# A conditioned transformer block: the order of the lead-in's loads, fillers, first scores and first turned maxima

**Profiler page.** One profiled execution on the slowest core, in us unless ns is written; L12 is line 12 of the kernel. 1 busy time (PEld: TensorE's weight loads), 2 busy tenths in 40 slices (PEclk: granted clock), 3 DMA queues, 4 the chain that ended last, 5 costly groups with the idle time before them and its releaser, 6 DMA issues.

```text
span 151.4 us, 4962 instructions
## 1 busy us (share of the span) xinstructions
PE 145.8 (96%) x1942; PEld 117.2 (77%) x1942; DVE 96.6 (64%) x276; ACT 88.3 (58%) x209; POOL 85.8 (57%) x243
## 2 busy tenths in 40 slices
PE   7999799999999999999999999999999999999992
PEld 2666688778878887788887878877788988988882
DVE  6778788768868889888887986854352553111102
ACT  3157677676697468459557656758843562462250
POOL 7536850945786881872863856477659777412110
PEclk9999999999999999999999999999999999999999
DMA  4995252152130158100100000000001011110111
GB/s 100 217 243 161 76 157 76 24 164 82 27 80 17 29 140 174 29 7 0 31 2 13 19 4 0 6 0 4 0 0 41 4 39 39 43 41 0 39 39 39
DMA packets 12008, 8.35 MB, mean 55 GB/s; under 512 B 1145, under 2 KB 11186, under 8 KB 11986
## 3 DMA queue, kind: packets, MB, share of 16 engines
q1 hardware_dynamic: 11810, 7.86, 19.7%
q10 hardware_dynamic: 176, 0.18, 0.6%
HBM read 6.23 MB, written 1.20 MB: 49 GB/s over the span
## 4 chain that ended last, share of the span: by engine, by line
PE 90%; POOL 3%; ACT 2%; DVE 2%; issue 1%; POOLq 0%
PE upper L1263 13%; PE lower L953 10%; PE upper L962 9%; PE upper L939 8%; PE upper L929 6%; PE lower L1014 6%; PE upper L1014 6%; PE upper L896 3%; PE upper L969 3%; PE lower L990 3%; PE upper L1006 2%; PE upper L946 2%; PE lower L979 2%; PE lower L921 2%; PE lower L903 2%; PE upper L1007 2%
## 5 line engine op out<-in xcount | busy, mean ns | idle before, releaser
L545 ACT ACTIVATE ex<-lower 128x1024 f32<-128x1024 f32 x32 | 31.0, 1021 | 25.0 <-PE lower L953 25.0
L754 DVE TENSOR_REDUCE nm<-upper 128x4 f32<-128x512 f32 x30 | 19.4, 686 | 7.0 <-PE upper L946 7.0
L1263 PE MATMUL upper<-w,hg 128*128 128x144 f32 (+2 forms) x160 | 21.3, 286 | 0.0
L1263 PEld LDWEIGHTS upper<-w,hg 128*128 128x128 f32 (+2 forms) x160 | 20.2, 190 | 0.6
L399 POOL TENSOR_TENSOR km<-kt,few 128x768 f32<-128x768 f32 x6 | 8.8, 1469 | 17.0 <-ACT kt L567 17.0
L760 DVE TENSOR_REDUCE nm<-upper 128x8 f32<-128x1024 f32 x15 | 18.2, 1215 | 0.0
L594 ACT ACTIVATE hg<-lower 128x256 f32<-128x256 f32 (+1 forms) x21 | 7.9, 382 | 16.9 <-PE lower L1015 16.7
L962 PE MATMUL upper<-ex,vp 128*32 128x128 f32 x512 | 17.3, 276 | 0.0
L953 PE MATMUL lower<-qa,km 32*128 32x128 f32 x384 | 14.5, 278 | 0.8 <-DVE qa L768 0.8
L864 DVE TENSOR_TENSOR fr<-upper,gates 128x144 f32<-128x144 f32 x16 | 4.7, 306 | 16.3 <-PE upper L1263 16.2
L962 PEld LDWEIGHTS upper<-ex,vp 128*32 128x32 f32 x512 | 13.0, 109 | 2.1 <-issue 0.3
(11 more groups left out here) (163 smaller groups left out, 342.1 us busy)
## 6 DMA issues: line engine op xcount, KB each, us to landing
gates<-gate_d SPq DMA_DIRECT2D x1, 1152.0 KB, 7.6
out_x<-yo SPq DMA_DIRECT2D x7, 144.0 KB, 1.9
gates<-gate_d SPq DMA_DIRECT2D x1, 864.0 KB, 6.5
xs<-in_x SPq DMA_DIRECT2D x4, 144.0 KB, 4.1
xs<-in_x SPq DMA_DIRECT2D x2, 288.0 KB, 4.1
bl<-left_d SPq DMA_DIRECT2D x2, 256.0 KB, 3.4
qt<-kt SPq DMA_DIRECT2D x6, 64.0 KB
k<-kt SPq DMA_DIRECT2D x24, 9.0 KB
```

Of the source, the lines that this page charges most:

```text
L545: nc.scalar.activation(ex[:, b % 2, 2 * i:2 * i + 2, :], lower[:, 2 * i:2 * i + 2, :], ACT.Exp, scale=SCALE).then_inc(ex_ready, 1)
L754: nc.vector.tensor_reduce(nm[:, r, TILE * j + MROW:TILE * j + MROW + 4], src[:, j, :].rearrange("p (h m) -> p h m", h=4), AX.X, ALU.max, n ...
L1263: mm = nc.tensor.matmul(bank(6 + b)[:, 0:D], hg[0:n, g % 2, c, b * N:(b + 1) * N], w2[0:n, c, :], start=(c == 0), stop=(c == NCH - 1))
```

**Timings so far.**

| | before |
|---|---|
| median of 3 runs | 153.64 us |
| profiled execution, its own time | 153.5 us |
| span of the profile | 151.4 us |
| PE (TensorE matmuls) busy | 145.8 us (96%) |
| DVE (VectorE) busy | 96.6 us (64%) |
| ACT (ScalarE) busy | 88.3 us (58%) |
| POOL (GpSimd) busy | 85.8 us (57%) |
| PE's share of the chain that ended last | 90% |

**Reference program.**

```python
ada = silu(cond_1152) @ w_ada + b_ada                     # 16 x 864
shift_a, scale_a, gate_a, shift_f, scale_f, gate_f = split(ada, 6)
x = x + gate_a[:, None] * attn(ln(x) * (1 + scale_a[:, None]) + shift_a[:, None])
h = ln(x) * (1 + scale_f[:, None]) + shift_f[:, None]
out = x + gate_f[:, None] * (gelu(h @ w_fc1 + b_fc1) @ w_fc2 + b_fc2)

def attn(h):                                              # for each sequence
    q, k, v = h @ w_qkv + b_qkv                           # 16 heads of 9
    return (softmax(q @ k.T * 9 ** -0.5) @ v) @ w_proj + b_proj
```

**Change tried.** Seven edits, all but one in the lead-in. The first rows of x are loaded ahead of the conditioning vectors. TensorE issues nine fillers in place of ten. The keys of batch 1 are multiplied after the fourth heads of batch 0's first pass in place of ahead of them. The maxima of batch 0 are turned ahead of batch 1's first pass in place of behind it, and VectorE adds them to the queries ahead of batch 1's maxima in place of between them. The memset of a row of `hg` goes from VectorE's beginning to the end of the loop's step u = 0, and TensorE's wait for it ahead of `turn(2, ...)` is gone.

```diff
+            x_load(0)
             sp.dma_start(cs[:, :, :], cond).then_inc(cond_in, 16)
-            x_load(0)
...
             nc.vector.memset(hlf[0:2 * LEFT, :], 1.0).then_inc(hlf_zero, 1)
-            nc.vector.memset(hg[96:97, :, NCH - 1, :], 1.0).then_inc(set_by_dve, 1)
...
             row_maxima(0, (None, lambda: mask_first(1, bank(5))))
             statistics(2)
-            row_maxima(1, (lambda: add_maxima(0), None))
+            add_maxima(0)
+            row_maxima(1)
...
                     left_over()
+                if u == 0:
+                    nc.vector.memset(hg[96:97, :, NCH - 1, :], 1.0).then_inc(set_by_dve, 1)
...
             pe.wait_ge(warm_set, 1)
-            keep_warm(10)
+            keep_warm(9)
...
             def fourth_of_first():
-
-                first_chunk(1, 2, C_K, bank(5)[:, 0:N], k0_done)
                 pe.wait_ge(both0_copied, 1)
                 pe.wait_ge(fourth_keys, 1)
...
             scores_q(0, fourth_of_first)
+            first_chunk(1, 2, C_K, bank(5)[:, 0:N], k0_done)
             first_chunk(1, 2, C_Q, bank(7)[:, 0:N], q0_done)
...
             pe.wait_ge(both0_copied, 2)
-            scores_q(1)
             pe.wait_ge(max_ready, 3)
             turn_maxima(0)
+            scores_q(1)
             pe.wait_ge(qa_ready, 1)
...
             first_chunk(2, 4, C_Q, bank(6)[:, 0:GT], q_done)
-            pe.wait_ge(set_by_dve, 1)
             pe.wait_ge(ones_set, 6)
```

**After the run.** The edit hardly moved the run time (+0.48%).

| | before | after |
|---|---|---|
| median of 21 executions each | 153.59 us | 154.76 us |
| ratio after to before, 95% interval | | 1.0048 (1.0031 to 1.0066) |
| profiled execution, its own time | 153.5 us | 155.98 us |
| span of the profile | 151.4 us | 153.9 us |
| PE busy | 145.8 us | 148.4 us |

The kernel became slower, by half a per cent, clear of the noise. The ratio leaves out executions more than 1.5% above the kernel's shortest, 7 of the 21 after the change (155.7 to 156.1 us), while the medians, 1.17 us apart, count them.

The account below looks back on a forecast made before the run. The prediction took TensorE, busy 96% of the span, to bound the kernel: 153.64 us less 0.5 us by the new order plus 0.1 us in the lead-in gave 153.2 us, with a range of 152.7 to 153.9 us.

Parts of the forecast that it names:

- The new order of scores and maxima gives 0.5 us: Ahead of batch 0's second pass: most of TensorE's 0.83 us gap closes, start at about 16.0 in place of 16.51 us.
- The conditioning lands so that the exponent starts at 3.2 us: In the lead-in: with x loaded first the conditioning lands later, moving ScalarE's exponent from 2.72 to an estimated 3.2 us.
- The ada product starts where it did and the lead-in loses 0.1 us: Lead-in: x's statistics still start at about 4.7 us, the ada product's start is unchanged, and 0.1 us is added.
- The wait behind nine fillers is short, so it costs its own length: TensorE ahead of the ada product: nine fillers, each taking 0.43 us, then a short wait, within the lead-in's 0.1 us.
- The stated way to end slower: Lead-in: conditioning lands only at about 4 us, behind x's bytes; silu steps, statistics and ada product slip 0.9 us: 154.0 us.
- The moved memset costs nothing: In the loop's step 0: the memset falls into an idle time of VectorE; no time was put on it.

**Why the prediction was wrong.**

The prediction was 153.2 us, from a gain of 0.5 us by the new order and a loss of 0.1 us in the lead-in. Measured were 154.76 us beside 153.59 us, above its range of 152.7 to 153.9 us. The main cause: loading x's rows first lands the conditioning at 4.2 us, TensorE stands idle ahead of the ada product, and most executions then lose 1.2 us or more to TensorE's clock. Of the 31 executions of the changed kernel 27 are in the two longer groups. In 16 of them, the median one among these, the mean clock is 0.986 to 0.989, which over 152.5 us works out to some 3.4 to 4.3 us at 1.2 GHz (an estimate, as none of them was profiled); of the other 11 two were profiled, and both ran at 1.2 GHz until about 13 us, where the old kernel had gone to 2.4 GHz at 5 us. The old kernel with this one edit, the other order of two loads, took 154.52 us beside 153.48 us (ratio 1.0064, 1.0027 to 1.01), and half of its executions paid 1.2 us more than the rest, at a mean clock of 0.989. The changed kernel with eleven fillers in place of nine, which fill the gap or most of it, took 153.63 us, 1.0 us less though it does more. For the median execution the terms add up: 0.5 us won by the order, 0.44 us lost by the late data and 1.2 us by the clock make 1.1 us, and its span, 152.5 us, is 1.1 us over that of the old kernel's profile.

- **The new order of scores and maxima gives 0.5 us: right.** With the loads in the old order and ten fillers, the new order took 152.94 us beside 153.48 us (ratio 0.9964, 0.9933 to 0.9994). The gap ahead of the second pass went from 0.83 to 0.43 us, and ScalarE's copies of the left rows end it, as the prediction had it.
- **The conditioning lands so that the exponent starts at 3.2 us: mis-sized.** It started at 4.18 us. The load is issued 0.5 us later than before, and takes 2.9 us behind x's 144 KB in place of 1.7 us ahead of them. The Trainium skill says in "DMA: Bandwidth & Descriptors", section "Two DMAs through the same engine are not ordered", that the descriptors of one queue start in order on an engine. The traces agree as far as they go: the same 10 KB took 1.2 us longer to land with the 144 KB ahead of them in the queue.
- **The ada product starts where it did and the lead-in loses 0.1 us: too small.** With x first alone, and in an execution at full clock, the first chunks, the products with the weights of keys, queries and values, started 0.44 us later. The statistics of x were only 0.3 us late; what ends last has become the ada product, whose 16 small products start 0.35 us later. This cancels the order's 0.5 us: the shortest executions of the changed kernel have the old span, 151.3 us.
- **The wait behind nine fillers is short, so it costs its own length: the step that failed.** The prediction dropped a filler for 0.43 us and put no price on the gap behind it but its length; the clock stands nowhere in its sum. With the conditioning as early as before and seven fillers, so that only the gap was made, the kernel took 154.98 us, where the same kernel with nine fillers took 153.39 us. In its profile the granted clock fell from 1.00 to 0.50 between 7.7 and 11.1 us, and the second pass came 1.16 us later than with nine. The Trainium skill puts this in "TensorE: Matmul & The Clock Gate", section "Part 1: The HAM clock gate", as "the default state is throttled, and activity releases the throttle", and says that the moment of the release varies by half a microsecond from run to run. The traces agree with the first: the fillers start at 0.43 us each, which is 1.2 GHz. With the second they agree in five profiles, where the first record at full clock starts between 4.03 and 5.04 us, and differ from it in two, where it starts at 13.33 and 13.39 us.
- **The stated way to end slower had the conditioning at about 4 us, at 154.0 us: right in direction, and for half of the reason.** The landing was right, though the range ended at 153.9 us, short of this case. The slip of silu steps and ada product that it put at 0.9 us was 0.44 us on TensorE, and the clock, which the prediction did not name, made up the rest.
- **The moved memset costs nothing: nothing speaks against it.** It was not tested alone, but it is a part of the variant that took 152.94 us, and behind the second pass's start both kernels keep TensorE busy for 131.3 us of some 135 us.

Two things stay open. The two longer groups have different courses. One is a fall of some 3.4 us behind an early rise, seen in the kernel with seven fillers and inferred for 16 executions of the changed kernel from the equal mean clock and the equal 1.2 us; none of the 80 executions of the two kernels without a gap had it (69 of the old one, 11 of the new order with ten fillers and the loads in the old order), while with nine fillers, where a profile shows a gap of 0.13 us, 2 of 8 did. How long the gap must be isn't shown: behind one of 0.33 us, with eleven fillers, the clock stayed up. The other is a rise only at 13 us, seen in both profiles of the changed kernel. It occurs without a gap, too: with the loads in the old order and ten fillers one execution of 11 had it, and 9 of 69 of the old kernel are long enough for it. It is more frequent in the changed kernel (11 of 31), but the old kernel with x first, which has a gap, had it in none of 10, so that the gap brings it about is likely and not shown. And what the ninth and tenth filler are worth with the conditioning first is thin: 4 of 8 executions with nine were in the longer groups, 1 of 11 with ten, at nearly equal shortest spans (150.4 and 150.7 us).

**What to carry to other kernels.**

Fillers that keep TensorE busy until its first real input is there aren't priced by their own length: cut one, or make the input later, only with the wait behind them in view, and look at several executions, since the loss comes in some and not in others. In the start of a kernel the small load on which a long chain hangs goes ahead of the large one; here the other order of two loads cost 1.04 us, more than the 0.54 us that a new order of the scores gave. Where a change has several parts, the good part can be had alone.

**What the hardware showed that was not expected.**

The changed kernel has three lengths, 151.3, 152.5 and 153.9 us, with nothing between, though its program is the same each time; where a trace shows the reason, it is how TensorE's clock went in the first 13 us. A gap of half a microsecond moved most executions out of the shortest. A rise of the clock can come at 13.4 us with TensorE busy for 96% or more of every microsecond from 1 us on. The granted clock of the windows stood at 1.00 where fillers of 512 columns took 0.43 us each and chunks of 128 columns started 0.43 us apart up to 13 us; only the fall in the kernel with seven fillers, of a clock that had risen before, stands in that column, as 0.50. To know the clock ahead of the first record, compare the steps of equal matmuls.
